# Adding halves of products with accumulating DMAs instead of GpSimd's adds, in a pairwise-interaction tower on one core

## What was changed

GpSimd issues 25 DMAs that add the second halves of a step's products onto the first halves in SBUF, in place of its 25 `tensor_tensor` adds. For this the four first halves of a step lie together in `prod`, followed by the four second halves; VectorE writes them so, in all stages, and its own folds become one instruction each. Completion is counted on ten semaphores in turn, 16 for each DMA. TensorE's program has the same matmuls in the same order.

```diff
+POOL_FOLDS = 10
...
+def fold_place(s, duo, n):
+
+    unit, part = divmod(duo, parts(s))
+    return QUAD * (duo % 2) + parts(s) * unit + n * parts(s) // 2 + part // 2
...
 def folds_before(s, k):
-    return 2 * (sum(len(FOLDED[t]) for t in range(s)) + sum(n < k for n in FOLDED[s]))
+    return sum(len(FOLDED[t]) for t in range(s)) + sum(n < k for n in FOLDED[s])
...
-            for k in POOL_FOLDED:
+            for n, k in enumerate(POOL_FOLDED):
                 pool.wait_ge(drained, units_before(LAST, k + 1))
-                both = products_at(LAST, k, 0, 2 * QUAD).rearrange("p (t h c) -> p t h c", h=2, c=STAGES[LAST][1])
-                nc.gpsimd.tensor_tensor(both[:, :, 0, :], both[:, :, 0, :], both[:, :, 1, :], ALU.add
-                                        ).then_inc(pool_folded, 1)
+                pool.dma_start(products_at(LAST, k, 0, QUAD), products_at(LAST, k, QUAD, QUAD), accum_op=ALU.add
+                               ).then_inc(pool_folded[n % POOL_FOLDS], 16)
...
                     if n == 1:
-                        to, of = to.rearrange("p (t c) -> p t c", c=cols), buffer(number)[:, :, 0:cols]
+                        to = products_at(s, k, fold_place(s, u, 0), 2).rearrange("p (t c) -> p t c", c=cols)
+                        of = buffer(number)[:, :, 0:cols]
...
-                        to = to.rearrange("p (t h c) -> p t h c", h=2, c=cols)
+                        to = products_at(s, k, 0, 2 * QUAD).rearrange("p (h t c) -> p t h c", h=2, c=cols)
+                        to = to[:, n * u:n * (u + 1), :, :]
...
                 dve.wait_ge(drained, units_before(s, k + 1))
-                cols = STAGES[s][1]
-                for f in range(2):
-                    both = products_at(s, k, QUAD * f, QUAD).rearrange("p (t h c) -> p t h c", h=2, c=cols)
-                    nc.vector.tensor_tensor(both[:, :, 0, :], both[:, :, 0, :], both[:, :, 1, :], ALU.add
-                                            ).then_inc(folded, 1)
+                first = products_at(s, k, 0, QUAD)
+                nc.vector.tensor_tensor(first, first, products_at(s, k, QUAD, QUAD), ALU.add).then_inc(folded, 1)
...
                 if by_pool:
-                    pe.wait_ge(pool_folded, sum(n <= k for n in POOL_FOLDED))
+                    number = POOL_FOLDED.index(k)
+                    pe.wait_ge(pool_folded[number % POOL_FOLDS], 16 * (number // POOL_FOLDS + 1))
...
                         if is_fold(k):
                             ones_at = window4[:, 28 - 4 * n:60 - 4 * n]
-                            at = place(s, g // 2 * 2 + part, g % 2)
+                            at = fold_place(s, g // 2 * 2 + part, g % 2)
```

More of the change, by code:

```diff
@@ L257, in build @@
         folded = sem("folded")
-        pool_folded = sem("pool_folded")
+        pool_folded = [sem(f"pool_folded{n}") for n in range(POOL_FOLDS)]
         summed = sem("summed")
```

## The computation

```python
e = jnp.stack([tbl_0[ids[:, 0]], ..., tbl_31[ids[:, 31]]], axis=1)   # 1024 x 32 x 64
p = e[:, ids_x, :]                       # 496 pairs (i < j) of 32 fields
q = e[:, ids_y, :]
pw = jnp.einsum('bpi,pij->bpj', p, w)    # w: 496 x 64 x 64
z = jnp.einsum('bpj,bpj->bp', pw, q)     # 1024 x 496
h = jnp.concatenate([z, dense_ctx], axis=1)
h = jnp.maximum(h @ W_top1 + b_top1, 0.0)      # 512 x 512
h = jnp.maximum(h @ W_top2 + b_top2, 0.0)      # 512 x 256
y = h @ W_top3                                 # 256 x 1
```

## Baseline

| | |
|---|---|
| time, median of 3 runs | 430.13 us (430.05 to 431.86) |
| the profiled execution: its own time | 432.47 us |
| its span | 430.7 us |
| TensorE matmul busy | 399.8 us (93%) |
| VectorE busy | 332.1 us (77%) |
| GpSimd busy | 306.8 us (71%) |
| fold on GpSimd (L357), 128x1024 onto 128x1024 | 25 times, 2368 ns each |
| fold on VectorE (L467), 128x512 or smaller | 80 times, 621 ns each |
| TensorE busy from 340 to 400 us | 60.0 of 60 us |
| VectorE busy from 340 to 400 us | 55.8 of 60 us |

### One profiled run, no edit

The page is one execution under the profiler, slowest core; times in us unless marked ns, Lnnn a source line. Parts: engine busy times, 40 slices in busy tenths (PEclk is TensorE's granted clock), DMA queues, the critical chain, the costliest instruction groups (busy, mean ns, idle before and its releaser), DMA issues.

```text
span 430.7 us, 11302 instructions
## 1 busy us (share of the span) xinstructions
PE 399.8 (93%) x4672; PEld 288.3 (67%) x4672; DVE 332.1 (77%) x369; ACT 125.0 (29%) x346; POOL 306.8 (71%) x285
## 2 busy tenths in 40 slices
PE   0777979979999999999999999999999999999997
PEld 0576868978977776766766666655667767767542
DVE  0168664886988789999988989997989988999400
ACT  1344330624063314210642303311336333000021
POOL 5777777777777777777777777777778658959400
PEclk9999999989999999999999999999999999999999
DMA  7349575585865854545646434623544534531000
GB/s 224 86 130 286 136 253 168 131 271 135 266 204 137 288 156 117 183 123 145 154 127 151 118 103 103 188 62 93 142 126 128 166 99 111 168 113 29 2 0 0
DMA packets 44951, 60.52 MB, mean 141 GB/s; under 512 B 10083, under 2 KB 20579, under 8 KB 44773
## 3 DMA queue, kind: packets, MB, share of 16 engines
q1 hardware_dynamic: 36708, 51.41, 39.1%
q0 software_dynamic: 8192, 8.40, 10.2%
HBM read 51.38 MB, written 0.00 MB: 119 GB/s over the span
## 4 chain that ended last, share of the span: by engine, by line
PE 80%; issue 4%; DVE 4%; POOL 3%; DMA 3%; ACT 3%; SPq 2%; DVEq 0%
PE pbuf L520 47%; PE zacc L547 19%; PE tps L502 4%; POOL rows L350 3%; PE pbuf L554 3%; DVE prod L443 3%; PE tps L554 3%; PE tps L560 2%; SPq L307 2%; PE pbuf L560 2%; ACT quarters L384 2%; DMA weights<-wtiles_d 1%; DVE prod L467 1%; PE tps L566 1%; DMA special<-xs 1%
## 5 line engine op out<-in xcount | busy, mean ns | idle before, releaser
L443 DVE TENSOR_TENSOR prod<-pbuf,quarters 128x1024 f32<-128x1024 f32 x224 | 259.4, 1216 | 63.0 <-PE pbuf L520 34.7
L350 POOL DMA_INDIRECT rows<-tbl_d,idx x256 | 248.1, 969 | 80.2 <-issue 77.2
L520 PE MATMUL pbuf<-xs,weights 64*128 64x256 f32 (+1 forms) x2480 | 247.5, 350 | 5.5 <-DVE prod L458 3.0
L520 PEld LDWEIGHTS pbuf<-xs,weights 64*128 64x128 f32 x2480 | 201.3, 193 | 49.1 <-issue 29.6
L547 PE MATMUL zacc<-prod,window 128*32 128x256 f32 (+1 forms) x1960 | 93.4, 332 | 3.8 <-ACT zs L390 2.8
L384 ACT ACTIVATE quarters<-tps 32x256 f32<-32x256 f32 (+1 forms) x280 | 92.6, 331 | 2.9
L547 PEld LDWEIGHTS zacc<-prod,window 128*32 128x32 f32 x1960 | 55.3, 109 | 35.9 <-issue 11.9
L357 POOL TENSOR_TENSOR prod<-prod 128x1024 f32<-128x1024 f32 x25 | 58.5, 2368 | 16.1 <-DVE prod L443 16.0
L370 ACT ACTIVATE xs<-tps 128x512 f32<-128x512 f32 (+1 forms) x36 | 19.8, 551 | 131.8 <-PE tps L502 125.3
L467 DVE TENSOR_TENSOR prod<-prod 128x512 f32<-128x512 f32 (+1 forms) x80 | 45.7, 621 | 0.2
L502 PE MATMUL tps<-ident,rows 128*128 128x128 f32 x128 | 22.7, 296 | 18.5 <-DMA rows<-tbl_d,idx 15.7
(11 more groups left out here) (14 smaller groups left out, 24.7 us busy)
## 6 DMA issues: line engine op xcount, KB each, us to landing
weights<-wtiles_d SPq DMA_DIRECT2D x155, 256.0 KB
special<-xs SPq DMA_DIRECT2D x96, 64.0 KB
rows<-tbl_d,idx POOLq DMA_INDIRECT x256, 2.7
special<-xs SPq DMA_DIRECT2D x64, 32.0 KB
wt<-wtop_d SPq DMA_DIRECT2D x1, 1024.0 KB
dense<-dense_d SPq DMA_DIRECT2D x1, 512.0 KB
wt<-wtop_d SPq DMA_DIRECT2D x1, 512.0 KB
idx<-ids_d SPq DMA_DIRECT2D x1, 112.0 KB, 2.8
```

The source lines that it names most:

```text
L350: pool.indirect_dma_start(rows[:, c % ROWS_RING, f * EMBED:(f + 1) * EMBED], None, tables[2 * j + f], bass.IndirectOffsetOnAxis(ap=idx[:, ...
L443: done = nc.vector.tensor_tensor(to, of, q, ALU.mult)
L520: done = nc.tensor.matmul(to[:, n, :], weights[a:a + EMBED, b % W_RING, duo * P:(duo + 1) * P], xs[a:a + EMBED, x_slot(s, i // 2), 0:cols] ...
```

## Measured

The edit cost 4.5% of the run time.

With the change the kernel takes 451.52 us (median of 4 runs, 450.17 to 457.51) against 430.12 us before; the ratio is 1.045, with an interval of 1.041 to 1.049. It is slower by 4.5%. Some executions of these kernels are disturbed and take over 1.5% longer than the fastest of the same kernel; the ratios leave them out, the medians do not. The profiled execution took 451.52 us, with a span of 449.7 us. The one before had taken 432.47 us, 2.35 above its kernel's median, so the two traces show 19.0 of the 21.4 us between the medians.

A forecast was written before the change was run, and what follows sets the result against it. The prediction took TensorE to bound the last stage; 65 us of accumulates plus 30 us of other transfers exceeded 81 us by 14, of which slack takes a few, giving 430 + 10 = 440 us, range 430 to 468.

The forecast's parts named there:

- GpSimd's adds were off the path: Last stage: GpSimd's 25 adds of 2.37 us are not on TensorE's chain, so removing them gains nothing directly.
- The gain of merging VectorE's folds: Other stages: VectorE's folds become 40 fewer instructions, but TensorE is full there too; counted under 1 us.
- The engine time of one accumulate: Last stage: 1.8 us at the copy's rate, 3.6 us if both operands count; middle rate taken, 2.6 us.
- both operands count: High end for each fold's DMA: the second operand's read counts too, 3.6 us each; nearly 40 us too long in all.
- Turning 95 us of DMA work into 10 us of loss: Last stage: 65 + 30 = 95 us of transfers, 14 too many, a few taken by slack; forecast 430 + 10.
- the 81 us from 328.85 to 410: Last stage up to the end of the closing sums: the time that 75 to 120 us of transfers stand against.
- the slack of the late sums: End of last stage: folds there have some 8 us before the closing sums, taking a few of the 14 us excess.
- 30 us of other transfers: Last stage: the other transfers' DMA time, added to 45 to 90 us for the twenty-five folds.
- Waits of 1 to 4 us for the single fold at the steps with 4 us of slack: Last stage, steps 12 and 14: issue and completion of a fold cost TensorE 1 to 4 us.
- the 4 to 6 us forecast: Last stage: with issue and completion, one fold takes some 4 to 6 us.

## Afterwards

### Why the prediction had the direction right and the size too small

**The main cause.** The kernel went from 430.1 to 451.5 us because the 25 accumulating DMAs, with the transfers that ran already, overfill the 16 DMA engines in the last stage. Each moves 0.52 MB onto SBUF and holds all engines for 2.74 us; with the 21.7 us of weights and other transfers that is 90 us of DMA work from 335 us on, so the folds queue up (8.4 us median from issue to landing) and TensorE, which bounds this kernel, waits for them. The last stage grew from 70.3 to 92.4 us. As plain copies of the same size, at 1.40 us each, the same DMAs left it at 73.1 us; with only 12 of the 25 folds done by accumulates it took 73.3 us; without 14.9 us of unrelated weight loads it took 79.4 us.

**GpSimd's adds were off the path: right.** Before the change TensorE was busy for 90.0 of the 90 us from 335 to 425, and GpSimd idled up to 5.3 us between its adds, so there was nothing to be had from removing them. With the adds put back on GpSimd in the new layout the loss was gone: 433.1 us beside 431.7 us for the kernel before.

**The gain of merging VectorE's folds, put under 1 us: right.** The changed kernel's profiled execution was 3.0 us ahead at the start of the last stage, but with the merged folds and GpSimd's adds the time was no better than before (ratio 1.0028), though VectorE's folds took 42.7 us in 40 instructions after the change where they had taken 45.7 us in 80.

**The engine time of one accumulate, taken in the middle between one and two times a copy, 2.6 us: nearly right, by luck.** It measured 2.74. The copy itself measured 1.40, not the 1.8 us worked out from the mean rate of the loads before, and the accumulate costs 1.96 copies, so of the two assumptions "both operands count" was the true one. A copy taken too long and a factor taken too small cancelled. The Trainium skill (DMA: Bandwidth & Descriptors, Where 436 GB/s comes from) gives 435 GB/s as the ceiling of SBUF-to-SBUF transfers, by which a copy of this size would take 1.2 us as an estimate; 1.40 us is what the trace shows.

**Turning 95 us of DMA work into 10 us of loss: this step failed.** The forecast set the work against the 81 us from 328.85 to 410, the end of the closing sums, found 14 us too many, and took some off for the slack of the late sums. The time grew by 21.4 us between the medians and by 19.0 between the traces. This was wrong in it:
- The slack of the late sums hid nothing; this is the part that made 10 us out of 14. The transfers were through at about 335 + 90 = 425 us, 15 us after 410. TensorE's six waits for accumulates, 10.4 us together, came before that, between 352 and 399 us, and each pushed back all that followed; after 398.27 us TensorE never waited again, and its closing sums began at 426.06 us in place of 407.01, 19 us later.
- The window opened late. GpSimd's first accumulate went out at 334.99 us, where its first add had begun at 328.85. Its gathers ahead of it had become slower (below). On the other side the work was 90 us and not 95: the forecast had counted 30 us of other transfers from 320 us on, and from 335 us on they took 24.8 us before the change and 21.7 after it. That the excess came out at 15 us where 14 were forecast is luck: these two misses cancelled.
- Waiting slows TensorE afterwards, which the forecast put at nothing. TensorE took 407.3 us for the matmuls that took 399.8 before; after a wait the granted clock stood at 0.50, the level of 1.2 GHz, and 32 product records took 6.22 us instead of 3.65. Some of these 7.5 us ran while the folds were late anyway; how many count on their own was not taken apart. The 2.6 us lost on those 32 records lie after the last wait and on the chain; whether the later folds would have landed in time for a faster TensorE was not tried.

**Waits of 1 to 4 us for the single fold at the steps with 4 us of slack: right in size.** With 12 of the 25 folds done by accumulates, the steps of least slack among them, TensorE waited 2.6 us for folds, 1.85 of them at one sum, and an accumulate landed 5.5 us (median) after its issue, within the 4 to 6 us forecast. With copies, with half-size accumulates and with 12 accumulates the last stage was 1.8 to 2.6 us longer than with GpSimd's adds in the same layout (73.1, 74.0 and 73.3 against 71.3 us), and 2.8 to 3.6 us longer than the 70.3 us before. What of that is issue, transfer or completion was not separated.

### What to carry to other kernels

Before work moves to DMAs, add up their engine time over the stretch in which they must be done, with all transfers that already run there, and count an SBUF-to-SBUF accumulate as two copies of its size, as it measured here. If the sum exceeds the stretch, take nothing off for slack at its end: here 15 us of excess came into the time as 19. If it fits, count each landing (4.5 us at the least here, for 0.52 MB) against the slack of its consumer. An add that is off the path is worth nothing to remove, and the transfers that replace it share the DMA engines with all others.

### What the runs showed of the hardware that had not been expected

**An accumulate against a copy.** For 128 x 4 KB within SBUF: 2.74 against 1.40 us of the 16 engines, 0.85 against 0.53 us of GpSimd for the issue, and at the least 4.5 against 2.8 us from issue to landing.

**A gather's issue on GpSimd takes longer when it begins during a fold on VectorE.** In every kernel with the merged folds the 256 gathers took 994 to 998 ns each on GpSimd, against 969 before, and ended 6 to 7 us later, also where GpSimd still did the adds. Timelines of GpSimd and VectorE in stage 3, with the adds put back on GpSimd and the folds merged:

```profile
283.93 0.94 POOL L358 DMA_INDIRECT rows<-tbl_d,idx  x1 [0.30 <-issue]
285.18 1.84 POOL L358 DMA_INDIRECT rows<-tbl_d,idx  x1 [0.30 <-issue]
287.32 0.94 POOL L358 DMA_INDIRECT rows<-tbl_d,idx  x1 [0.30 <-issue]
...
292.31 1.68 POOL L358 DMA_INDIRECT rows<-tbl_d,idx  x1 [0.30 <-issue]
...
296.80 0.95 POOL L358 DMA_INDIRECT rows<-tbl_d,idx  x1 [0.30 <-issue]
```

```profile
284.99 2.35 DVE L475 TENSOR_TENSOR prod<-prod 128x1024 f32<-128x1024 f32 x2
...
291.95 1.23 DVE L475 TENSOR_TENSOR prod<-prod 128x1024 f32<-128x1024 f32 x1
...
296.99 1.21 DVE L475 TENSOR_TENSOR prod<-prod 128x1024 f32<-128x1024 f32 x1
```

The gathers that begin during a fold, whose inputs are both in SBUF, take 1.84 and 1.68 us. The one at 296.80, which began 0.19 us ahead of its fold, takes 0.95 us, and so do those beside products read from PSUM. Before, with folds cut in two, the stretched ones took 1.14 to 1.44 us, and one that began at 259.87 us among six short folds took 0.94:

```profile
286.18 2.49 DVE L467 TENSOR_TENSOR prod<-prod 128x512 f32<-128x512 f32 x4
...
293.23 1.29 DVE L467 TENSOR_TENSOR prod<-prod 128x512 f32<-128x512 f32 x2
```

```profile
287.02 1.26 POOL L350 DMA_INDIRECT rows<-tbl_d,idx  x1 [0.30 <-issue]
...
293.60 1.14 POOL L350 DMA_INDIRECT rows<-tbl_d,idx  x1 [0.31 <-issue]
```

The Trainium skill (SBUF — State Buffer, Who interferes with whom) says that a VectorE instruction with two SBUF inputs contends with a GpSimd instruction that reads SBUF, for a shared read interface. The rows agree with it, if the gather's read of its indices is such a read; a longer VectorE instruction would then hold GpSimd off for longer at a time. The other way round, with the adds put back on GpSimd, a VectorE fold that began during a run of them took 3.97 us instead of 1.22 to 1.30. That mechanism was read from the overlaps and not tried by itself.
